# The row maxima's small transfers, issued from ScalarE's queue

## What was changed

The function that issues the two transfers of a part is moved from SyncE's program to ScalarE's. ScalarE calls it right behind its copy of the same part, and waits there for the copy's own semaphore. The transfers, their sizes and their semaphores stay the same.

```diff
@@ SyncE's program
-            def place_max_rows(part):
-                n, g, first, count = MAX_PARTS[part]
-                heads = slice(GH * g + first // NT, GH * g + (first + count) // NT)
-                sp.wait_ge(max_rows_copied, part + 1)
-                for r in range(2):
-                    dst = q_stack[96 + r:97 + r, n, heads, :].bitcast(F32)
-                    sp.dma_start(dst.rearrange("r s (t q) -> r (s t) q", q=P),
-                                 max_rows[count * r:count * r + count, part, :]).then_inc(max_rows_placed[part], LDMA)
...
             stack_group(0, 0)
             stack_group(0, 1)
-            place_max_rows(0)
-            place_max_rows(1)
             stack_group(1, 0)
             for g in range(GROUPS):
                 sp.wait_ge(stacked[g], PIECES * LDMA)
             load(wgc[:], wgT[0].rearrange("p (c f) -> p c f", c=CT), wgc_loaded)
             stack_group(1, 1)
-            for part in range(2, len(MAX_PARTS)):
-                place_max_rows(part)
             store(0)
             store(1)
@@ ScalarE's program
+            def place_max_rows(part):
+                n, g, first, count = MAX_PARTS[part]
+                heads = slice(GH * g + first // NT, GH * g + (first + count) // NT)
+                act.wait_ge(max_rows_copied, part + 1)
+                for r in range(2):
+                    dst = q_stack[96 + r:97 + r, n, heads, :].bitcast(F32)
+                    act.dma_start(dst.rearrange("r s (t q) -> r (s t) q", q=P),
+                                 max_rows[count * r:count * r + count, part, :]).then_inc(max_rows_placed[part], LDMA)
...
             copy_max_rows(0)
+            place_max_rows(0)
...
             exp_tiles(0, 0, 0, 2)
             copy_max_rows(1)
+            place_max_rows(1)
             exp_tiles(0, 0, 2, 2)
...
             exp_tiles(0, 0, 4, 10)
             copy_max_rows(2)
+            place_max_rows(2)
             exp_tiles(0, 0, 14, 2)
             place_masks(0, 1)
             for part, (n, g, last) in ((3, (0, 1, (0, 0))), (4, (1, 0, (0, 1)))):
                 exp_tiles(n, g, 0)
                 copy_group(*last)
                 exp_tiles(n, g, 4, 10)
                 copy_max_rows(part)
+                place_max_rows(part)
                 exp_tiles(n, g, 14, 2)
```

## The computation

```python
q = (x @ Wq.T).reshape(b, n, NH, DK)
k = (x @ Wk.T).reshape(b, n, NH, DK)
v = (x @ Wv.T).reshape(b, n, NH, DK)
scores = jnp.einsum('bqhd,bkhd->bhqk', q, k) / jnp.sqrt(jnp.float32(DK))
mask = (adj != 0)[:, None, :, :]
scores = jnp.where(mask, scores, -jnp.inf)
attn = jax.nn.softmax(scores, axis=-1)
c = jnp.einsum('bhqk,bkhd->bqhd', attn, v).reshape(b, n, h)
gate = jax.nn.sigmoid(jnp.concatenate([c, x], axis=2) @ Wg.T + bg)
return gate * x + (1.0 - gate) * c
```

## Where the time went without the edit

| what | value |
|---|---|
| time, median of 3 runs | 167.3 us (165.25 to 167.36) |
| the profiled execution: its own time | 165.24 us |
| the profiled execution: span of its slowest core | 163.3 us (161.0 to 163.3 over the cores) |
| TensorE busy (matmul) | 143.6 us, 88% |
| VectorE busy | 117.3 us, 72% |
| ScalarE busy | 82.1 us, 50% |
| GpSimd busy | 73.7 us, 45% |
| chain that ended last | TensorE 56%, VectorE 22%, DMA 7% |
| mean granted TensorE clock of the slowest core | 0.973 of full speed |

### Profiler output for the unedited kernel

One profiled execution on the slowest core, in us unless ns is written; L12 is line 12 of the kernel. 1 busy time (PEld: TensorE's weight loads), 2 busy tenths in 40 slices (PEclk: granted clock), 3 DMA queues, 4 the chain that ended last, 5 costly groups with the idle time before them and its releaser, 6 DMA issues.

```text
span 162.9 us, 2274 instructions; the slowest of 8 cores (161.0 to 163.3 us)
## 1 busy us (share of the span) xinstructions
PE 143.6 (88%) x760; PEld 93.3 (57%) x760; DVE 117.3 (72%) x300; ACT 82.1 (50%) x158; POOL 73.7 (45%) x85
## 2 busy tenths in 40 slices
PE   4999999989957699899996899896899999998850
PEld 4589999767746467486422544243339566643740
DVE  0379692499385889999727378489989488999591
ACT  3125963502534252646661676639354368863712
POOL 3306260080157920000079991999939300754631
PEclk9999999999999999999999699999999999999995
DMA  3999998100399900008996000000000000000303
GB/s 77 237 361 284 302 319 274 36 0 0 109 232 232 203 2 2 0 2 244 243 206 155 0 2 4 2 2 0 0 0 2 6 0 0 0 2 0 123 10 129
DMA packets 9665, 15.48 MB, mean 95 GB/s; under 512 B 949, under 2 KB 3253, under 8 KB 9654
## 3 DMA queue, kind: packets, MB, share of 16 engines
q1 hardware_dynamic: 9654, 15.34, 35.2%
HBM read 7.87 MB, written 1.05 MB: 55 GB/s over the span
## 4 chain that ended last, share of the span: by engine, by line
PE 56%; DVE 22%; DMA 7%; issue 5%; ACT 3%; POOL 3%; SPq 3%; POOLq 1%; DVEq 0%
PE s_ps L457 9%; DVE s_ps L1047 6%; PE av_ps L505 5%; PE work_ps L422 5%; PE st_ps L486 5%; PE st_ps L587 4%; PE work_ps L375 4%; DMA k_stack<-xs 4%; DMA q_stack<-max_rows 3%; PE st_ps L476 3%; DVE probs L1098 3%; SPq L304 2%; DVE mixing L1114 2%; PE work_ps L547 2%; PE misc_ps L412 2%
## 5 line engine op out<-in xcount | busy, mean ns | idle before, releaser
L1047 DVE CUSTOM_DVE_ANT_0 s_ps<-s_ps,mask_q 128x512 f32<-128x512 f32 x64 | 43.9, 704 | 16.6 <-PE s_ps L457 16.4
L1299 POOL TENSOR_TENSOR probs<-probs 128x512 f32<-128x512 f32 x28 | 35.3, 1290 | 31.0 <-PE av_ps L505 30.4
L860 ACT ACTIVATE probs<-st_ps 128x512 f32<-128x512 f32 x50 | 28.6, 601 | 27.5 <-PE st_ps L486 26.5
L457 PE MATMUL s_ps<-k_stack,q_stack 96*128 96x512 f32 x64 | 28.2, 450 | 3.5 <-DVE row_max L1047 2.1
L486 PE MATMUL st_ps<-q_stack,k_stack 98*128 98x512 f32 x50 | 26.7, 552 | 1.9 <-DMA q_stack<-max_rows 1.9
L457 PEld LDWEIGHTS s_ps<-k_stack,q_stack 96*128 96x128 f32 x64 | 12.2, 194 | 17.6 <-DVE row_max L1047 10.0
L505 PE MATMUL av_ps<-probs,v 128*32 128x512 f32 x128 | 16.8, 603 | 0.0
L476 PE MATMUL st_ps<-mask_k,ident_bf 128*128 128x512 bf16 x35 | 13.9, 397 | 0.1
L486 PEld LDWEIGHTS st_ps<-q_stack,k_stack 98*128 98x128 f32 x50 | 10.1, 203 | 2.9 <-DMA q_stack<-max_rows 2.4
L1098 DVE TENSOR_TENSOR probs<-probs 128x2048 f32<-128x2048 f32 (+1 forms) x4 | 8.9, 2218 | 2.7 <-PE av_ps L505 2.3
L476 PEld LDWEIGHTS st_ps<-mask_k,ident_bf 128*128 128x128 bf16 x35 | 3.4, 98 | 12.2 <-ACT probs L860 7.8
(11 more groups left out here) (195 smaller groups left out, 304.6 us busy)
## 6 DMA issues: line engine op xcount, KB each, us to landing
q_stack<-q_parts SPq DMA_DIRECT2D x12, 256.0 KB, 5.2
k_stack<-xs SPq DMA_DIRECT2D x12, 256.0 KB, 6.4
probs<-in_adjT SPq DMA_DIRECT2D x2, 1024.0 KB, 11.6
adj_in<-in_adj SPq DMA_DIRECT2D x2, 1024.0 KB, 14.9
att<-in_xT SPq DMA_DIRECT2D x2, 512.0 KB, 8.4
y<-in_x SPq DMA_DIRECT2D x2, 512.0 KB, 14.2
out_x<-out_sb SPq DMA_DIRECT2D x4, 256.0 KB, 2.5
w_in<-in_w SPq DMA_DIRECT2D x1, 256.0 KB, 3.2
```

Of the source, the lines that this page charges most:

```text
L457: pe.matmul(s_ps[:, tile % 2, :], q_stack[0:96, n, s, qt * P:(qt + 1) * P], k_stack[0:96, n, s, :], start=True, stop=True).then_inc(s_read ...
L860: act.activation(probs[:, kt, h4, :], st_ps_of(tile), ACT.Exp, scale=SCALE).then_inc(probs_ready, 1)
L1047: dve.tensor_tensor_reduce(s_ps[:, tile % 2, :], s_ps[:, tile % 2, :], mask_q[:, n, i % NT, :], 1.0, 2 * MASKED, ALU.add, ALU.max, row_max ...
L1299: last = pool.tensor_tensor(probs[:, kt, h4], probs[:, kt, h4], probs[:, kt - 1, h4], ALU.add)
```

## Timing with the edit

Change in run time: -1.1%.

| | before | changed |
|---|---|---|
| time, median of 20 runs each | 165.69 us | 164.24 us |
| ratio, 95% interval | | 0.9891 (0.9857 to 0.9925) |
| the profiled execution: its own time | 165.24 us | 165.44 us |
| the profiled execution: span over its cores | 161.0 to 163.3 us | 159.5 to 163.6 us |

A forecast was written before the change was run, and what follows sets the result against it. It took TensorE as busiest, at 88% of the span, with the chain of waits mostly over it. 2.0 us of wait plus about 1.0 of clock, less 1.3, gave 1.7 us gained: 165.6 us, 8 in 10 between 163.0 and 168.2.

The forecast's parts named there:

- The transfer stands behind the big ones in its queue, so another queue lets it land in 2 to 3 us: Third placement of row maxima: its 5.61 us landing is time behind twelve 256 KB stack transfers; ScalarE's queue avoids standing behind them.
- its other side: Three issue pairs on ScalarE each stop TensorE 1.2 us and the transfer lands late: 3.6 us lost, 171 us.
- The wait of 2.0 us goes: TensorE's single wait for the third placement, at matmul L486, disappears if the transfer lands in 2 to 3 us.
- About 1.0 us of clock comes back: Granted clock falls to 0.6 for about 4 us behind the wait; up to 1.5 us may return, about 1.0 counted.
- ScalarE's issues cost 1.3 us: Issue pairs of 1.2 us delay ScalarE's exponentials and TensorE: 0.5 us lost in parts 4 and 5 each, 0.3 in part 2.
- SyncE's stack transfers start no earlier, since VectorE's mask holds them: On SyncE's queue, later stack transfers are held by VectorE's mask, so moving the placements away does not start them earlier.

## Review

### Why the prediction was right, and which of its terms were not

The time was forecast 1.7 us lower, and it came 1.45 us lower by the medians, 1.8 us by the ratio. The forecast of 165.6 us started from 167.3 us, the median of three runs; over 20 runs the kernel before takes 165.69 us, and the changed kernel 164.24 us. The direction was right, and so was the clock as one source of the gain. That the size came out is luck: three terms missed, and the misses cancelled (the wait gave back 0.35 us instead of 2.0, the clock 1.27 instead of 1.0, and the costs of 1.3 us did not show).

**The main cause.** The kernel became faster because TensorE idles less ahead of the matmul that waits for the third of the five pairs of small transfers, and the granted clock no longer falls behind that wait. In the profile before, six of eight cores ran at 0.5 of the full clock for a stretch behind it, and the stage from ScalarE's copy of the first group's attention result to its fourth copy of the maxima took 10.82 us in the median; in the profile of the changed kernel none fell there, and the stage takes 9.55 us. That is 1.27 us, beside 0.35 us in the stage ahead of it, in which TensorE waits. With six useless matmuls put into the wait and no transfer moved, no clock fell there and the ratio was 0.989 (0.9845 to 0.9935), the gain of the whole change: this shows that the idle stretch makes the clock fall, and what the fall costs. It holds beyond one profile: over all cores of the executions that count for the ratios the mean granted clock is 0.981 before, 0.986 with the change and 0.987 with the useless matmuls. The Trainium skill, "TensorE: Matmul & The Clock Gate", Part 1, says that the throttled state is the default and that activity releases it. The traces agree, with 0.50 granted behind the idle stretch on six cores before and 1.00 on all eight where it was filled.

**"The transfer stands behind the big ones in its queue, so another queue lets it land in 2 to 3 us": wrong.** This is the step that failed. The pair landed in 5.4 us from ScalarE's queue against 5.6 us from SyncE's, and TensorE's wait went from 2.0 to 1.5 us on core 0 instead of to nothing. It does stand behind the big stack transfers, but from the other queue just as much. Packets moved on core 0 of the changed kernel, from 82.4 to 85.5 us, from 85.5 to 86, from 86 to 88, and then the end of it, from 87.40 to 87.67 and from 87.67 to 88.4 (queue: packets, MB, share of the 16 engines):

```profile
q1 hardware_dynamic: 369, 0.66, 106.6%
...
q1 hardware_dynamic: 65, 0.13, 109.6%
...
q1 hardware_dynamic: 78, 0.12, 28.3%
q10 hardware_dynamic: 64, 0.02, 5.5%
...
q1 hardware_dynamic: 4, 0.01, 6.1%
q10 hardware_dynamic: 1, 0.00, 0.6%
...
q10 hardware_dynamic: 3, 0.00, 0.4%
```

q1 is SyncE's queue, q10 ScalarE's. The first transfer was issued from 82.48 us on, and none of its 64 packets with its twin's moved before 86 us, when SyncE's queue was nearly empty. The last of q1 ends at 87.66 us and the pair's last data packet at 87.72; in the kernel before, with both in SyncE's queue, these are 88.70 and 88.76 us. This distance of 0.06 us is the same on all 68 cores of the ten profiles in which the pair was issued behind the stack transfers, from either queue. The Trainium skill, "DMA: Bandwidth & Descriptors", Queues, rings and completion order, says that each DMA engine takes packets from its queues in turn. By that the small transfers would have gone in between, if the engines had them as work by then, which no run shows. This trace shows no such turn for 3.5 us, and the measurement decides. With the small pair issued ahead of the last six stack transfers, from SyncE's own queue, it landed in 1.9 us at most, TensorE did not wait, and the ratio was 0.9775 (0.9702 to 0.9849). The prediction had named the late landing as its other side, with 3.6 us lost; the landing came so, the loss did not.

**"The wait of 2.0 us goes": mis-sized.** The stage with the wait got 0.35 us shorter in the median. Of the idle stretch, 0.3 us went at its front: ScalarE's issue puts its last two exponentials 1.2 us later, and TensorE reaches the wait 4.84 us behind ScalarE's third copy of the maxima instead of 4.55 (on core 0, 87.05 - 82.21 and 87.64 - 83.09). That is no time won in itself. Another 0.3 us went at its end, where TensorE goes on 6.20 us behind the copy, in the median, instead of 6.52. The stack transfers' last packet came earlier by as much in this profile, 5.32 us behind the copy instead of 5.62.

**"About 1.0 us of clock comes back": right in kind, and 1.27 us on six of eight cores in size.** It was expected because the wait would vanish; it came though most of the wait stayed.

**"ScalarE's issues cost 1.3 us": wrong.** The third to the fifth pair hold ScalarE for 1.14 to 1.19 us each and the second for 1.30. But from the second copy of the maxima to the third both kernels take 14.8 us, from the fourth to the fifth 19.96 and 19.95 us, and from there to the end 35.35 us. What is lost is taken back in ScalarE's next wait: behind the fourth copy its longest idle stretch is 1.6 us instead of 2.5, and behind the fifth the last two exponentials follow each other without the waits of 0.6 us that stood ahead of each.

**"SyncE's stack transfers start no earlier, since VectorE's mask holds them": right that they do not.** The first of them is issued 11.43 us ahead of the third copy before, and 11.42 us with the change. What holds them was not tested.

**Which part of the change it is.** With the third pair alone on ScalarE's queue the ratio was 0.9923 (0.9853 to 0.9993), no core fell in its profile, and the mean granted clock over its executions was 0.987. With the delay on ScalarE alone, made by copies that nobody reads, the ratio was 1.0044 (1.0001 to 1.0087) and the clock 0.982; with the other four pairs alone 0.996 (0.9919 to 1.0001) and 0.982; with the third pair issued behind the two exponentials 0.9982 (0.9929 to 1.0034) and 0.981. The times alone do not tell the third pair from the other four, since the intervals overlap; the clock does, though only four executions with the third pair alone count. So, as far as these show, the clock comes back with the third pair issued by ScalarE ahead of its exponentials. This holds back TensorE's front by 0.3 us, and in the two profiled kernels that have it no core idled over 1.53 us. It is not the queue that brings the pair forward, since from either queue it ends 0.06 us behind the stack transfers. What stays open is why these ended by 5.51 us behind the copy on all 16 cores of those two kernels, while with the same delay and SyncE's queue they ended as late as 6.19. They ended early (5.11 us in the median) in one profile in which the third pair came from SyncE's queue, so it may be chance between executions. It also stays open whether the other four pairs give a small gain of their own.

### What to carry to other kernels

A small transfer that is late behind big ones may not be helped by another issuing engine: look at which queue's packets the DMA engines are moving, and put the small one ahead of the big ones if these have slack. A wait of TensorE costs its length and, where the clock falls behind it, the slowed matmuls too; here the change won 0.35 us of the first and 1.27 us of the second, so compare the granted clock of all cores behind a wait before counting what it is worth. An issue that delays an engine off the critical path can cost less than its own length, as here, where the engine's next wait took it up.

### What the runs showed of the hardware that was not expected

- Two transfers from an otherwise empty queue moved no packet for 3.5 us, while another queue's transfers kept the DMA engines full. From either queue their last data packet ended 0.06 us behind the last packet of those transfers, on all 68 cores.
- Whether the clock falls behind an idle stretch is not decided by its length alone. Over all profiles it fell behind 0 of 22 stretches of under 1.3 us, 12 of 29 of 1.3 to 1.6 us and 13 of 17 longer ones. One of 2.17 us left it up (core 6 of the kernel before), one of 1.32 us did not (core 4 with ScalarE's delay alone).
- The same stack transfers, whose first packet moved 10.1 to 10.3 us ahead of the copy on all 68 cores, ended up to 1.3 us earlier or later from one core or execution to another (4.9 to 6.2 us behind the copy).
